# Masks fetched at the start of a turn, the second norm's transposes one turn later, experts' units between the last tasks

## What was changed

SyncE issues both mask loads for batch b + 2 first in turn b, where it issued them after the queries. GpSimd's order in a turn is new: first norm of b + 2, high and low halves of b - 2, the mask conversions, weights, and last the second norm of b - 1. The transposes of the second norm and the logits move from units 25 and 27 of the next turn to units 1 and 3 of the turn after it; in the last turn those of batch 6 stay, at units 26 and 28. The second maximum's transpose moves from unit 29 to 28. The order of the passing tasks is now a list. The experts' code goes into a function that both branch bodies call, their first units begin before the last batch's tasks, and VectorE instead of GpSimd splits units 1 and 2.

```diff
             for b in range(B - 1):
+                if b + 2 < B:
+                    mask_q(b + 2)
+                    mask_t(b + 2)
                 pad_keys(G * (b + 1) + 1)
                 if b + 3 < B:
                     context(b + 3)
@@ -308,8 +327,6 @@
                 pad_keys(G * (b + 1) + 3)
                 if b + 2 < B:
                     queries_to_scratch(b + 2)
-                    mask_q(b + 2)
-                    mask_t(b + 2)
                     pad_keys(G * (b + 2))
...
                 if b:
                     x_plus_bo(b - 1)
+                if b + 2 < B:
+                    ln_x(b + 2)
+                if b >= 2:
+                    h_halves(b - 2)
                 if b + 1 < B:
                     bias_t(b + 1)
                 if b + 2 < B:
-                    ln_x(b + 2)
                     bias_q(b + 2)
+                if 2 <= b < 2 + EARLY_E:
+                    weight_halves(b - 2)
                 if b:
                     ln_x1(b - 1)
-                    h_halves(b - 1)
-                if 2 <= b < 2 + EARLY_E:
-                    weight_halves(b - 2)
+            h_halves(B - 2)
             x_plus_bo(B - 1)
             ln_x1(B - 1)
             h_halves(B - 1)
...
-            pool.wait_ge(g_lo_ok, 1)
-            for v in range(1, POOLS):
-                pool.wait_ge(g_hi_ok, v + 1)
-                pool.tensor_tensor(g_lo[:, v % 2, :], gw[v % 2], g_hi[:, v % 2, :].bitcast(F32), ALU.subtract).then_inc(g_lo_ok, 1)
+            v = POOL_UNIT
+            pool.wait_ge(g_lo_ok, v)
+            pool.wait_ge(g_hi_ok, v + 1)
+            pool.tensor_tensor(g_lo[:, v % 2, :], gw[v % 2], g_hi[:, v % 2, :].bitcast(F32), ALU.subtract).then_inc(g_lo_ok, 1)
...
-                    if b:
-                        if j == 11:
-                            attn_t_copy(b - 1)
-                        if j == 25:
-                            x1_t_copy(b - 1)
+                    if b >= 2 and j == 1:
+                        x1_t_copy(b - 2)
+                    if b and j == 11:
+                        attn_t_copy(b - 1)
+                    if b == B - 1 and j == 27:
+                        x1_t_copy(b - 1)
...
-                    if j == 30 and b + 1 < B:
+                    if j == 29 and b + 1 < B:
                         shift(2 * b + 2)
                     if b:
                         if j == 7:
@@ -826,9 +847,9 @@
                             residual(b - 1)
                         if 16 <= j <= 19:
                             x1_statistics(b - 1, j - 16)
-                        if j == 27:
-                            logits_out(b - 1)
-                    elif j == 16:
+                    if b >= 2 and j == 3:
+                        logits_out(b - 2)
+                    if b == 0 and j == 16:
                         dve.wait_ge(ld_x, 16)
                         x_statistics(slice(2 * QT, TT), 4 * QT + 11)
                     if b + 2 < B:
@@ -839,7 +860,9 @@
                     if b == B - 1 and j == 19:
                         router(0)
                     if b == B - 1 and j == 28:
-                        weights_out(0, [banks[:, 0, :], banks[:, 1, :]])
+                        logits_out(b - 1)
+                    if b == B - 1 and j == 30:
+                        weights_out(0, [banks[:, 2, :], banks[:, 7, :]])
...
             normalise(B - 1, 1)
+            first_weigh(0)
             residual(B - 1)
             for step in range(4):
                 x1_statistics(B - 1, step)
-            first_weigh(0)
+            lo_half(0)
             first_weigh(1)
+            first_weigh(2)
+            lo_half(1)
+            first_weigh(3)
             logits_out(B - 1)
-            router(1, lambda: (lo_half(0), first_weigh(2)), lambda: first_weigh(3))
-            first_weigh(POOLS)
+            router(1, lambda: lo_half(2), lambda: first_weigh(4))
             weights_out(1, acc[2:4])
-            dve.wait_ge(g_lo_ok, POOLS)
-            lo_half(POOLS)
-            first_weigh(POOLS + 1)
-            for v in range(POOLS + 2, len(FIRST)):
+            dve.wait_ge(g_lo_ok, POOL_UNIT + 1)
+            for v in range(5, len(FIRST)):
                 first_weigh(v)
...
+                        if b >= 2:
+                            if j == 1:
+                                transpose_x1(b - 2, passing("x1_t", b - 2))
+                            if j == 3:
+                                if b == 2:
+                                    pe.wait_ge(ld_c, 64)
+                                route(b - 2, passing("logits", b - 2))
                         if b:
                             if j in (7, 9):
                                 transpose_heads(b - 1, (j - 7) // 2, passing(f"heads_t{(j - 7) // 2}", b - 1))
@@ -1058,15 +1075,9 @@
                                 transpose_attn(b - 1, passing("attn_t", b - 1))
                             if j == 15:
                                 project_o(b - 1, passing("wo", b - 1))
-                            if j == 25:
-                                transpose_x1(b - 1, passing("x1_t", b - 1))
-                            if j == 27:
-                                if b == 1:
-                                    pe.wait_ge(ld_c, 64)
-                                route(b - 1, passing("logits", b - 1))
                         if j == 13:
                             transpose_max(2 * b + 1, passing("max_t", 2 * b + 1))
-                        if j == 29 and b + 1 < B:
+                        if j == 28 and b + 1 < B:
                             transpose_max(2 * b + 2, passing("max_t", 2 * b + 2))
                         if b + 2 < B:
                             if j == 17:
@@ -1077,9 +1088,14 @@
                                 project_q(b + 2, passing("q", b + 2))
                         if b + 1 < B and j == 19:
                             project_v(b + 1, passing("v", b + 1))
+                        if b == B - 1 and j == 26:
+                            transpose_x1(b - 1, passing("x1_t", b - 1))
                         if b == B - 1 and j == 28:
+                            route(b - 1, passing("logits", b - 1))
+                        if b == B - 1 and j == 30:
                             pe.wait_ge(max_done, B * UNITS)
-                            transpose_weights(0, [banks[:, 0, :], banks[:, 1, :]])
+                            pe.wait_ge(*taken("logits", b - 1))
+                            transpose_weights(0, [banks[:, 2, :], banks[:, 7, :]])
...
-            kept = pe.value_load(all_kept[0:1, 0:1])
-            with pe.If(kept > 0):
-                attention(masked=False)
-            with pe.If(kept < 1):
-                attention(masked=True)
...
-            last_n = B * G - 1
-            values(last_n, 2)
-            values(last_n, 3)
-            pe.wait_ge(lg_ok, B - 1)
-            transpose_heads(B - 1, 0, bank_of("heads_t0", B - 1))
-            pe.wait_ge(hlo_ok, B // 2)
-            pe.wait_ge(cwt_ok, 2)
-            hidden(*unit(0))
-            transpose_heads(B - 1, 1, bank_of("heads_t1", B - 1))
-            transpose_attn(B - 1, bank_of("attn_t", B - 1))
-            project_o(B - 1, bank_of("wo", B - 1))
-            pe.wait_ge(exp_done, B * UNITS)
-            hidden(*unit(1))
-            sum_b2(0)
-            hidden(*unit(2))
-            transpose_x1(B - 1, bank_of("x1_t", B - 1))
-            pe.wait_ge(x1_ok, B)
-            route(B - 1, bank_of("logits", B - 1))
-            hidden(*unit(3))
-            output(*unit(0))
-            for v in (1, 2):
-                hidden(*unit(v + AHEAD))
-                output(*unit(v))
-            hidden(*unit(6))
-            transpose_weights(1, acc[2:4])
-            output(*unit(3))
-            hidden(*unit(7))
-            output(*unit(4))
-            sum_b2(1)
-            pe.wait_ge(hlo_ok, B)
-            for v in range(5, NEXP * UNITS_E):
-                if v + AHEAD < NEXP * UNITS_E:
-                    hidden(*unit(v + AHEAD))
-                output(*unit(v))
+            def experts():
+
+                last_n = B * G - 1
+                pe.wait_ge(hlo_ok, B // 2)
+                hidden(*unit(0))
+                values(last_n, 2)
+                values(last_n, 3)
+                pe.wait_ge(cwt_ok, 2)
+                transpose_heads(B - 1, 0, passing("heads_t0", B - 1))
+                transpose_heads(B - 1, 1, bank_of("heads_t1", B - 1))
+                pe.wait_ge(exp_done, B * UNITS)
+                hidden(*unit(1))
+                transpose_attn(B - 1, passing("attn_t", B - 1))
+                sum_b2(0)
+                project_o(B - 1, bank_of("wo", B - 1))
+                hidden(*unit(2))
+                output(*unit(0))
+                hidden(*unit(3))
+                output(*unit(1))
+                transpose_x1(B - 1, passing("x1_t", B - 1))
+                hidden(*unit(4))
+                pe.wait_ge(x1_ok, B)
+                route(B - 1, bank_of("logits", B - 1))
```

(58 more changed lines are left out.)

## What the kernel has to compute

```python
def _layernorm(x): return (x - mean(x)) / sqrt(var(x) + 1e-5)
# x (8, 256, 128), ctx (8, 512, 128), mask (8, 256, 512) bool, all ones here
q, k, v = layernorm(x) @ Wq.T + bq, ctx @ Wk.T + bk, ctx @ Wv.T + bv   # 16 heads of 8
scores = where(mask, q @ k.T / sqrt(8), -inf)
x = x + tanh(g_xattn) * (softmax(scores) @ v @ Wo.T + bo)
h = layernorm(x)
probs = softmax(h @ router_w + router_b)             # 16 experts
c = the top 4 of probs, divided by their sum, 0 elsewhere
out = sum over e of c[:, e] * (gelu(h @ w1[e] + b1[e]) @ w2[e] + b2[e])   # 128 -> 256 -> 128
return x + tanh(g_ffn) * out
```

## The kernel as it stood

| | us |
|---|---|
| time, median of 3 runs (583.96 to 586.5) | 584.27 |
| the profiled execution's own time | 582.76 |
| its span | 580.6 |
| TensorE matmul busy | 481.0 (83%) |
| VectorE busy | 407.6 (70%) |
| ScalarE busy | 324.3 (56%) |
| GpSimd busy | 155.4 (27%) |

### Its profile

The page is one execution under the profiler, slowest core; times in us unless marked ns, Lnnn a source line. Parts: engine busy times, 40 slices in busy tenths (PEclk is TensorE's granted clock), DMA queues, the critical chain, the costliest instruction groups (busy, mean ns, idle before and its releaser), DMA issues.

```text
span 580.6 us, 8248 instructions
## 1 busy us (share of the span) xinstructions
PE 481.0 (83%) x2908; PEld 326.8 (56%) x2908; DVE 407.6 (70%) x694; ACT 324.3 (56%) x481; POOL 155.4 (27%) x245
## 2 busy tenths in 40 slices
PE   4497997499299299299479998568999999999996
PEld 2254664266166156156246655346787777777784
DVE  5499686187087178268348775049899999999997
ACT  2335565166166156256346666155677777777773
POOL 7210030510430350250160405055042233224200
PEclk9569899599699689789879998788999999999999
DMA  8791433133132222321402200500412422342211
GB/s 258 195 242 51 119 91 109 28 91 92 45 109 77 61 74 74 99 55 38 117 18 70 60 1 2 151 1 1 149 72 91 160 113 90 115 157 91 90 74 72
DMA packets 34475, 52.40 MB, mean 90 GB/s; under 512 B 9104, under 2 KB 20768, under 8 KB 32704
## 3 DMA queue, kind: packets, MB, share of 16 engines
q1 hardware_dynamic: 33040, 51.04, 28.7%
q10 hardware_dynamic: 1392, 0.80, 0.6%
HBM read 41.20 MB, written 11.40 MB: 91 GB/s over the span
## 4 chain that ended last, share of the span: by engine, by line
PE 67%; DVE 13%; POOL 7%; issue 5%; DMA 3%; ACT 2%; SPq 2%; ACTq 0%; DVEq 0%; POOLq 0%
PE banks L1019 13%; PE banks L1033 12%; PE banks L1132 12%; PE banks L1004 9%; PE banks L1119 4%; PE banks L1120 4%; PE banks L1121 4%; DVE maxes L676 3%; DVE k_pad L853 3%; POOL xn L415 2%; DMA maskq_u<-in_maskq 2%; DVE probs L849 2%; PE banks L944 1%; SPq L224 1%; PE banks L937 1%
## 5 line engine op out<-in xcount | busy, mean ns | idle before, releaser
L676 DVE TENSOR_REDUCE maxes<-banks 128x1 f32<-128x512 f32 x256 | 166.9, 685 | 108.6 <-PE banks L1004 108.5
L504 ACT ACTIVATE probs<-banks 128x512 f32<-128x512 f32 x256 | 143.7, 598 | 80.9 <-PE banks L1019 79.8
L1019 PE MATMUL banks<-q_shift,k_pad 128*128 128x256 f32 x512 | 124.0, 327 | 0.2 <-DVE q_shift L700 0.2
L1019 PEld LDWEIGHTS banks<-q_shift,k_pad 128*128 128x128 f32 x512 | 87.7, 198 | 44.8 <-ACT probs L504 28.8
L1004 PE MATMUL banks<-k_pad,q_stack 128*128 128x512 f32 x256 | 108.1, 435 | 1.9 <-DVE all_kept L801 1.9
L1132 PE MATMUL banks<-k_pad,w_hi 128*128 128x512 f32 x256 | 93.9, 409 | 1.8 <-DVE k_pad L853 1.3
L1033 PE MATMUL banks<-probs,v_one 128*32 128x256 f32 x1024 | 86.9, 410 | 4.9 <-issue 4.9
L849 DVE TENSOR_TENSOR probs<-probs,v_one 128x1024 f32<-128x1024 f32 x64 | 81.3, 1272 | 10.5 <-ACT probs L583 3.3
L853 DVE TENSOR_TENSOR k_pad<-probs,k_pad 128x1024 fp32r<-128x1024 f32 x61 | 86.7, 1421 | 1.4 <-ACT k_pad L589 0.7
L589 ACT ACTIVATE k_pad<-probs 128x1024 fp32r<-128x1024 f32 x64 | 68.0, 1063 | 29.0 <-PE banks L1132 21.9
L583 ACT ACTIVATE probs<-banks,b 128x1024 f32<-128x1024 f32 x64 | 71.5, 1119 | 17.0 <-PE banks L1121 17.0
(11 more groups left out here) (120 smaller groups left out, 483.3 us busy)
## 6 DMA issues: line engine op xcount, KB each, us to landing
v_one<-expert_weights SPq DMA_DIRECT2D x12, 1024.0 KB, 4.5
k_pad<-k_rows SPq DMA_DIRECT2D x128, 64.0 KB, 1.9
k_rows<-k_hi SPq DMA_DIRECT2D x16, 256.0 KB, 3.1
q_stack<-q_rows SPq DMA_DIRECT2D x32, 128.0 KB, 2.8
w_raw<-in_experts SPq DMA_DIRECT2D x16, 256.0 KB, 4.7
v_one<-expert_weights SPq DMA_DIRECT2D x8, 512.0 KB, 4.9
ctx_t<-in_ctx_t SPq DMA_DIRECT2D x8, 256.0 KB, 2.7
k_rows<-k_lo SPq DMA_DIRECT2D x8, 256.0 KB, 3.0
```

The costliest lines, as they stand in the source:

```text
L504: act.activation(probs[:, kt:kt + 2, i, :], st[u % 3].rearrange("p (k q) -> p k q", k=2), ACT.Exp, scale=SCALE).then_inc(exp_done, 1)
L676: dve.tensor_reduce(maxes[:, b % 2, qt, g, i:i + 1], sc[n % 3], AX_X, ALU.max).then_inc(max_done, 1)
L1019: last = pe.matmul(st[u % 3][:, s * NQ:(s + 1) * NQ], k_pad[u // 8 % KBUFS][:, i, (kt + s) * P:(kt + s + 1) * P], q_shift[:, u // 16 % 2, ...
```

## On the chip

Run time went down by 11.4%.

The changed kernel takes 517.75 us (517.32 to 519.36), where the kernel before took 584.33 us in the same series. The ratio is 0.8859, with a 95% interval of 0.883 to 0.8888. The profiled execution has a span of 515.4 us, 65.2 us less than before.

A forecast was written before the change was run, and what follows sets the result against it. In turns 1 to 5 TensorE sets the pace, stopping once a turn for GpSimd's normalised rows, held behind a late mask fetch. Sum: 584.3 - 57 - 4 - 5 - 6 + 3 = 515 us, range 507 to 525.

The forecast's parts named there:

- Five waits, 57 us: Turns 1 to 5, second norm's transpose: TensorE's idling for GpSimd's rows, about 11.4 us a turn, goes; 57 us gained.
- Rows due most of a turn before they are asked for: Second norm's transpose: it asks for GpSimd's normalised rows due most of a turn earlier; no size of its own.
- Three shorter waits, 4 us: The other three of TensorE's eight waits at the second norm's transpose: about 4 us more gained.
- The clock, 5 us: TensorE after each stop: mean clock 0.97 over 32.5 us loses about 1 us per turn; 5 us gained.
- The passage to the experts, 6 us: Where the branch body is left: most of 4.9 us unexplained TensorE waits plus about 2 us of reordering; 6 us gained.
- The 2 us expected from the new order: Passage to the experts: the reordering's share of the 6 us gain there, about 2 us.
- The maximum's transpose one unit earlier, 3 us lost: Maximum's transpose, one step sooner after its producer: perhaps 0.5 us a turn, 3 us lost.

## Review

### Why the prediction was right, and which terms were mis-sized

The prediction was 515 us (507 to 525); 517.75 us lies inside. The main cause of the outcome is the one it named: in turns 1 to 5 TensorE stood still for about 11.5 us each, because GpSimd, in its fixed order, waited for a mask that SyncE fetched late, before it could normalise the rows that TensorE transposes next. In these turns TensorE's idle time fell from 57.9 to 3.2 us. With the earlier mask fetch alone, everything else as before, the kernel took 525.78 us, 58.1 us less; with the complete change but the late fetch it took 550.26 us, and TensorE waited 32.8 us for the same rows, against 4.4 us with the early fetch. So the fetch is the larger part, and moving the transposes a turn on cannot stand in for it. That the sum came out within 3 us is in part luck: the clock gave 3.3 us more than foretold, the shorter waits and the passage together about 6 us less, and 1.7 us went at the start, which had no term.

Step by step, predicted and measured:

- **Five waits, 57 us.** Measured 57.9 us of idle time before, none of it left on this transpose. Right.
- **Rows due most of a turn before they are asked for.** Too generous: they are ready 8 us before TensorE takes them, a quarter of a turn of 33.5 us. It was enough for no turn to wait; with the earlier fetch alone the margin was 0.7 us.
- **Three shorter waits, 4 us.** Only 1.7 us came back: they were 0.4, 1.9 and 3.9 us, and the last two are still 1.1 and 3.4 us. The step failed because it let them vanish. The two that remain belong to the last two batches, whose transposes have no later turn to move to.
- **The clock, 5 us.** Measured 8.3 us: the five turns' matmuls were busy for 172.22 us, at mean clocks of 0.85 to 0.89 with the stops counted in, and are busy for 163.94 us at 1.00. The term was mis-sized: it was taken from one turn with a mean of 0.97 after a stop, where the five stretches after the stops have 0.94 to 0.97, and its window begins at 157.00 us, while TensorE had come back at 155.83 us and the clock stayed at 0.50 until 158.5 us.
- **The passage to the experts, 6 us.** The term was too large. To the last store's issue 5.2 us were gained, 1.3 us of them in the shorter waits above, and 1.5 us were lost again behind it: 2.4 us. The 4.9 us of unexplained waiting at the end of the branch body did go: with the experts written behind the bodies 4.5 us of it returned and the time was 521.88 us. The 2 us expected from the new order are not seen: in that run the stretch from the last turn's output projection to the store was 1.6 us longer than in the kernel before. TensorE waits 8.6 us for the first split units there, where it waited 1.3 us before.
- **The maximum's transpose one unit earlier, 3 us lost.** With it put back the kernel took 514.68 us, so it costs 3.1 us. Right.
- **Not in the sum:** the start and turn 0 take 1.7 us longer. The trace shows 0.5 us of waits for the negated maxima in turn 0; the rest stays open. With the experts behind both bodies, where the code up to there is the same, TensorE came to turn 1's output projection at 88.54 us in place of 89.33 us, so half of the 1.7 us is no more than what two executions of the same code differ by.

For the passage, the Trainium skill (Runtime: NRT & Kernel Launch, section Instruction fetch mechanics) says that a taken branch whose target is not yet in the engine's instruction memory waits for a fetch. The trace agrees in place: TensorE pauses for 1.8 us as it leaves the body and for 3.1 us six matmuls later, both pauses vanish when the experts lie inside the body, and 1.5 us then appear behind the last matmul. That these pauses are code fetches no run shows directly.

### What to carry to other kernels

An engine that is idle 73% of the time can still set the pace, if one operation in its fixed order waits for a late transfer and something urgent stands behind it; look at what the idle engine waits for, not at its share. Fetch the operands of such an operation well ahead of it before moving its consumers: here three moved lines gave 58 of 67 us, and the moved consumers widened the margin from 0.7 to 8 us. When a consumer is moved closer to its producer, by even one unit, price the wait in every turn.

### What the runs showed of the hardware

- Here the stops of TensorE cost more than their length. Behind the one that ended at 155.83 us the granted clock was 0.50 (1.2 GHz) until 158.5 us and 1.00 (2.4 GHz) from 159 us on. Over the five turns the same work needed 8.3 us more busy time, 14% on top of the 57.9 us of idling.
- A mask conversion on GpSimd lengthened a short VectorE operation beside it. In the changed kernel the conversion now begins right after the row maxima of a batch, together with the negated maxima:

```profile
152.34 0.25 DVE L708 TENSOR_SCALAR neg_m<-maxes 128x8 fp32r<-128x8 f32 x2
152.46 1.04 POOL L373 TENSOR_SCALAR maskq<-maskq_u 128x1024 bf16<-128x1024 uint8 x1 [7.84 <-issue]
152.62 0.98 DVE L712 SCALAR_TENSOR_TENSOR neg_m<-maxes,neg_m 128x8 f32<-128x8 f32 x2
...
153.75 0.41 PE L988 MATMUL banks<-ident,neg_m 128*128 128x128 f32 x2 [0.30 <-DVE neg_m L712]
```

  The pair of operations at L712 took 0.98 us and ended at 153.60 us, just behind the conversion (153.50 us); TensorE waited 0.30 us for it. In the changed kernel all five pairs that stand beside a conversion took 0.98 us, and the others there took 0.26 us. With the late fetch, where no conversion stands beside one, none of these operations took more than 0.181 us by itself. The Trainium skill (GPSIMD Engine Reference, section Specifications) says that GpSimd shares its SBUF interfaces with VectorE and contends with VectorE instructions that have two SBUF inputs. This one has two, and the trace agrees. Where such a conversion is placed matters to both engines.
- The time behind the issue of the last store changed with the code's place. With the experts' code once behind the bodies it was 2.35 us (kernel before) and 2.4 us (the two runs with the fetch alone and with the experts put back); with the experts in both bodies it was 3.85 us, and 4.2 and 4.5 us in the runs with the maximum's transpose put back and with the late fetch.
